# Loads paced at the start, latent scores moved ahead of a transpose, and the last tile of an attention and ternary FFN kernel worked in halves

**Profile.** How to read it: one execution, slowest core, us unless ns; L and a number is a source line. 1 busy time by engine, 2 the same in 40 slices (tenths; PEclk the granted TensorE clock), 3 DMA queues, 4 the chain that set the end, 5 groups by cost and what they waited for, 6 DMA issues and landing times.

```text
span 1337.5 us, 31173 instructions; the slowest of 8 cores (1332.6 to 1337.5 us)
## 1 busy us (share of the span) xinstructions
PE 1278.4 (96%) x10923; PEld 841.0 (63%) x10952; DVE 704.2 (53%) x1428; ACT 362.8 (27%) x1032; POOL 338.5 (25%) x396
## 2 busy tenths in 40 slices
PE   5999999999999999999998899999999999999993
PEld 4554444454444999999964566666666666666751
DVE  3577666111111111112266567888887887777774
ACT  1430000000010100001112354545444554444432
POOL 0072121110110101100000234444444444434322
PEclk9999999999999999999998999999999999999997
DMA  5532122331331331313283233222332323332101
GB/s 175 158 119 59 47 92 57 108 102 48 102 95 47 103 103 41 96 54 99 84 245 127 97 107 95 91 72 98 102 102 87 100 84 104 105 93 84 49 18 48
DMA packets 96712, 123.59 MB, mean 92 GB/s; under 512 B 5552, under 2 KB 74928, under 8 KB 96304
## 3 DMA queue, kind: packets, MB, share of 16 engines
q1 hardware_dynamic: 44720, 94.32, 23.2%
q10 hardware_dynamic: 51840, 27.27, 6.8%
HBM read 83.17 MB, written 38.40 MB: 91 GB/s over the span
## 4 chain that ended last, share of the span: by engine, by line
PE 87%; DVE 5%; issue 4%; ACT 2%; DMA 1%; SPq 0%; DVEq 0%; ACTq 0%; POOL 0%; POOLq 0%
PE pp L560 27%; PE pp L564 15%; PE pp L942 15%; PE pp L865 5%; PE pp L824 4%; PE pp L924 4%; PE pp L967 4%; PE pp L712 3%; PE pp L882 3%; PE pp L726 1%; PE pp L659 1%; PE pp L630 1%; DMA xr<-x 1%; PE pp L551 1%; DVE small L1015 1%
## 5 line engine op out<-in xcount | busy, mean ns | idle before, releaser
L1714 POOL TENSOR_SCALAR Pb<-Pb,small,gls 128x256 f32<-128x256 f32 x240 | 166.8, 706 | 290.8 <-DVE small L1274 290.2
L560 PE MATMUL pp<-T,S 128*128 128x512 f32 x384 | 169.0, 592 | 1.5 <-DVE T L1069 1.3
L560 PEld LDWEIGHTS pp<-T,S 128*128 128x128 f32 x384 | 72.8, 190 | 93.4 <-issue 93.4
L1100 DVE SCALAR_TENSOR_TENSOR stage<-pp,U 128x512 f32<-128x512 f32 x72 | 49.8, 691 | 154.0 <-PE pp L560 88.9
L942 PE MATMUL pp<-wob,mix 128*128 128x512 f32 x256 | 126.7, 608 | 0.0
L942 PE MATMUL pp<-woa,mix 128*128 128x512 f32 x256 | 125.7, 605 | 0.0
L1579 ACT ACTIVATE Pb<-pp,small 128x256 f32<-128x256 f32 x240 | 112.5, 477 | 30.9 <-DVE small L1266 30.3
L1590 ACT COPY PTb<-pp 128x512 f32<-128x512 f32 (+1 forms) x128 | 66.8, 574 | 171.4 <-PE pp L882 171.0
L1676 POOL TENSOR_TENSOR S<-raw 128x512 f32<-128x512 f32 x8 | 10.1, 1268 | 344.9 <-DMA raw<-wv 192.3
L1096 DVE SCALAR_TENSOR_TENSOR U<-pp,s 128x512 f32<-128x512 f32 x24 | 16.6, 691 | 149.9 <-PE pp L560 77.8
L865 PEld LDWEIGHTS pp<-lpr,Gp 128*128 128x128 f32 x640 | 80.1, 191 | 23.8 <-issue 22.4
(11 more groups left out here) (139 smaller groups left out, 2111.5 us busy)
## 6 DMA issues: line engine op xcount, KB each, us to landing
xr<-x SPq DMA_DIRECT2D x16, 512.0 KB, 3.7
q_d<-stage ACTq DMA_DIRECT2D x32, 256.0 KB, 2.3
k_d<-stage ACTq DMA_DIRECT2D x32, 256.0 KB, 2.3
v_d<-stage ACTq DMA_DIRECT2D x32, 256.0 KB, 2.3
kring<-k_d SPq DMA_DIRECT2D x16, 512.0 KB, 5.1
grb<-gr_d SPq DMA_DIRECT2D x32, 256.0 KB, 4.3
vring<-v_d SPq DMA_DIRECT2D x16, 512.0 KB, 3.5
qring<-q_d SPq DMA_DIRECT2D x16, 512.0 KB, 5.7
```

What stands on the lines that cost most here:

```text
L560: i = E.matmul(bank, left[:, k], right[:, k], start=opens and k == 0, stop=k == 3, skip_group_check=True)
L1100: E.scalar_tensor_tensor(out, psum[bank], 0.125 if u < 4 else 1.0, part[:], OP.mult, OP.add).then_inc(done, 1)
L1714: E.tensor_scalar(probs(H)[:, 0:n], probs(H)[:, 0:n], col(c_r + H % 16), gl_s[:, t, H % 16:H % 16 + 1], OP.mult, OP.mult).then_inc(g_sc, 1)
```

**Starting point.**

| what | value |
|---|---|
| time, median of 3 runs | 1339.19 us (1338.59 to 1360.07) |
| the profiled execution's own time | 1339.1 us |
| its span, slowest core | 1337.5 us (the cores: 1332.6 to 1337.5) |
| PE (TensorE matmul) busy | 1278.4 us, 96% |
| DVE (VectorE) / ACT (ScalarE) / POOL (GpSimd) busy | 704.2 / 362.8 / 338.5 us |
| PE busy in 0 to 20 us, 20 to 40 us | 7.87, 15.89 us |
| PE busy in 1290 to 1310 us, 1310 to 1338 us | 19.07, 6.67 us |
| mean granted TensorE clock, share of full speed: whole span / 1310 to 1338 us | 0.989 / 0.71 |
| chain that ended last | PE 87%, DVE 5%, issue 4%, ACT 2%, DMA 1% |

**Computes.**

```python
x = x + layernorm(attention(layernorm(x)))
x = x + layernorm(ffn(layernorm(x)))

def attention(h):                      # 1024 wide, 16 heads of 64
    Q, K, V = h @ wq, h @ wk, h @ wv
    local = window_attention(Q, K, V)  # each token sees 256 keys
    GQ = h @ wgq                       # 8 latent heads of 64
    GK, GV = pool(h @ wgk), pool(h @ wgv)   # means of 32 tokens: 64 latents
    lp = softmax(mask(GQ @ GK.T / 8))       # "latent scores"
    rem = (lp @ GV) @ r_out_w
    return (sigmoid(Q . gate_l) * local + sigmoid(Q . gate_r) * rem) @ w_out

def ffn(h):                            # per token: scale, round, ternary weights
    s = 127 / max(max(abs(h)), 1e-5)
    return (clip(round(h * s), -128, 127) / s) @ (tern * weight_scale).T + bias
```

**Patch.** It has three parts. At the start, the constant `eps` is written by VectorE and no longer loaded; `x` tile 1 is issued ahead of weight blocks 1 to 3, and SyncE waits for landed loads before it issues more; VectorE handles tiles 0 to 3 strictly one after another, statistics then rows. In slot 0 the first half of the latent scores of tile 14 (4 of 8 products) runs between the two score steps, ahead of `transpose_latents(13)`, and is no longer after `transpose_p`. At the end, the last tile's projection result is copied earlier, two steps of tiles 13 and 14 are moved behind those of tile 15, the whole numbers `kq` of tile 15 are written in two halves, their transposes go to two banks, the FFN product starts after the first half, the statistics of its first half run before the second half is there, and the last norm, residual sum (now on VectorE, before on GpSimd) and store go by halves on two queues.

```diff
@@ -288,6 +288,10 @@
 
             return 32 if bk < 7 else 0
+
+        def shift(e):
+
+            return col(64 if e == NT - 1 else c_sh + e % 2)
 
...
@@ -371,12 +375,14 @@
             load_x(0)
             E.dma_start(out=ident[:], in_=ident_h).then_inc(d_id, 16)
-            E.dma_start(out=eps, in_=eps_h).then_inc(d_id, 16)
             load_wa(0)
+            load_x(1)
+            E.wait_ge(d_x[0], 16)
             load_wa(1)
-            load_x(1)
             load_wa(2)
+            E.wait_ge(d_wa[0], 16)
             load_wa(3)
+            E.wait_ge(d_x[1], 16)
             for t in range(2, 10):
...
@@ -536,9 +542,12 @@
                     E.wait_ge(v_y1, NT - 2)
                     load_xs(NT - 1)
-                store_y(f)
-            for i in range(2):
-                E.wait_ge(d_y[i], 16 * 8)
+                if f < NT - 1:
+                    store_y(f)
+            E.wait_ge(v_last, 1)
+            E.dma_start(out=y_h[128 * (NT - 1):, 0:512], in_=yo[1][:, 0:512]).then_inc(d_y[1], 16)
+            E.wait_ge(d_y[0], 16 * 8)
+            E.wait_ge(d_y[1], 16 * 9)
 
...
@@ -946,24 +955,31 @@
             def transpose_k(e, half, pairs):
                 E.wait_ge(a_pt, pairs)
-                if half:
+                last = e == NT - 1
+                if last:
+                    E.wait_ge(a_kq, NT + half)
+                    E.wait_ge(v_gt, NSLOT)
+                elif half:
                     E.wait_ge(a_kT, 2 * e + 1)
                 else:
                     E.wait_ge(a_kq, e + 1)
                     E.wait_ge(v_idb, 1)
                 for r in range(4):
                     c = 4 * half + r
-                    i = E.matmul(psum[4][:, 128 * r:128 * (r + 1)], kq[:, 128 * c:128 * (c + 1)],
+                    i = E.matmul(psum[4 + half * last][:, 128 * r:128 * (r + 1)], kq[:, 128 * c:128 * (c + 1)],
                                  ident_b[:], start=True, stop=True)
                 i.then_inc(p_kT, 1)
 
             def ffn(f, half):
-                E.wait_ge(a_kT, 2 * f + 2)
+                split = f == NT - 1 and half == 0
+                E.wait_ge(a_kT, 2 * f + 2 - split)
                 if f <= NT - 2 - half:
                     E.wait_ge(a_ao, min(2 * f + 4 + half, 2 * NT))
                 else:
                     E.wait_ge(v_z, 2 * f - 1 + half)
                 for ic in range(8):
+                    if split and ic == 4:
+                        E.wait_ge(a_kT, 2 * f + 2)
                     i = E.matmul(psum[7 - half], kT[:, ic], tern[:, ic, 512 * half:512 * (half + 1)],
...
@@ -976,20 +992,21 @@
                     scores(2 * P)
                     if P == 0:
+                        late_scores(14, 0)
                         transpose_latents(13)
                     scores(2 * P + 1)
                 if 2 <= P < NSLOT + 2:
                     values(P - 2)
                 if drain:
                     transpose_p(P - 1, 2 * f + 2 if c == 0 and f >= 0 else 0)
-                if t == 0:
+                if 1 <= P < NC:
                     late_scores(14 + P // 2, P % 2)
                 if P in (3, 5):
                     transpose_latents(13 + P // 2)
                 if 0 <= w < NT:
                     out_proj(w, half, k)
                     out_proj(w, half, k + 1)
-                if c == 3 and 0 <= e < NT:
+                if c == 3 and 0 <= e < NT and P != NSLOT + 3:
                     transpose_k(e, 0, min(2 * P - 1, 2 * NSLOT))
...
@@ -997,10 +1014,13 @@
                 if c == 0 and 0 <= f < NT:
                     ffn(f, 0)
-                if c == 3 and 0 <= e < NT:
+                if c == 3 and 0 <= e < NT and P != NSLOT + 3:
                     transpose_k(e, 1, min(2 * P, 2 * NSLOT))
                 if 0 <= w < NT:
                     out_proj(w, half, k + 3)
+                if P == NSLOT + 3:
+                    transpose_k(e, 0, 2 * NSLOT)
+                    transpose_k(e, 1, 2 * NSLOT)
                 if c == 2 and 0 <= f < NT:
...
@@ -1075,11 +1095,13 @@
 
             E.memset(col(c_d), 1.0).then_inc(v_one0, 1)
-            ln_stats(0)
-            ln_rows(0)
-            ln_stats(1)
-            ln_stats(2)
-            for t in range(1, NT):
+            E.memset(eps, 1.0e-5).then_inc(v_one0, 1)
+            for t in range(4):
+                ln_stats(t)
+                ln_rows(t)
+            ln_stats(4)
+            ln_stats(5)
+            for t in range(4, NT):
                 ln_rows(t)
...
@@ -1331,6 +1353,12 @@
                                        OP.mult, OP.add).then_inc(v_z, 1)
 
+            def last_shift(f):
+                E.wait_ge(a_rs4, f + 1)
+                chained(E.scalar_tensor_tensor(col(c_nb + 3), col(c_mv + 6), -1.0,
+                                               col(c_rs + 3), OP.mult, OP.mult))
+                E.tensor_tensor(col(c_nb + 3), col(c_nb + 3), shift(f), OP.add).then_inc(v_nb4, 1)
+
             for P in range(NC * (NT + 3) + 1):
...
@@ -1341,8 +1369,11 @@
                     chained(i)
                     aggregate(1).then_inc(v_var2, 1)
-                if c == 1 and second:
+                if c == 1 and second and f != NT - 2:
                     ffn_out(f, 0)
+                if P == NC * NT + 9:
+                    E.wait_ge(v_z, 2 * f + 1)
+                    bn(3, z[f % 2], 0)
                 if c == 3 and second:
...
@@ -1372,17 +1403,23 @@
                 if c == 2 and first:
                     quantize(e)
+                if c == 2 and f == NT - 2:
+                    last_shift(f - 1)
+                    ffn_out(f, 0)
                 if c == 3 and second:
                     E.wait_ge(v_z, 2 * f + 2)
-                    bn(3, z[f % 2], 0)
+                    if f < NT - 1:
+                        bn(3, z[f % 2], 0)
                     chained(bn(3, z[f % 2], 1))
                     aggregate(3).then_inc(v_var4, 1)
-                if c == 0 and f >= 1:
-                    E.wait_ge(a_rs4, f)
-                    chained(E.scalar_tensor_tensor(col(c_nb + 3), col(c_mv + 6), -1.0,
-                                                   col(c_rs + 3), OP.mult, OP.mult))
-                    E.tensor_tensor(col(c_nb + 3), col(c_nb + 3), col(c_sh + (f - 1) % 2), OP.add
-                                    ).then_inc(v_nb4, 1)
+                if c == 0 and f >= 1 and f != NT - 2:
+                    last_shift(f - 1)
+
+            for half in range(2):
+                hs = slice(512 * half, 512 * (half + 1))
+                E.wait_ge(a_n4, NT + half)
+                E.tensor_tensor(yo[1][:, hs], yo[1][:, hs], y1[(NT - 1) % 3][:, hs], OP.add
+                                ).then_inc(v_last, 1)
 
...
@@ -1447,9 +1484,8 @@
                 send(u, j, 0, 1, stage[4], d_c12)
 
-            E.wait_ge(v_one0, 1)
+            E.wait_ge(v_one0, 2)
             E.activation(col(c_s), col(c_d), AF.Ln)
-            E.wait_ge(d_id, 32)
             rs1(0)
...
@@ -1600,25 +1636,44 @@
                 if e:
                     E.wait_ge(p_kT, 2 * e)
-                E.activation(kq[:], ub[:], AF.Copy, bias=-MAGIC).then_inc(a_kq, 1)
+                for hs in ((slice(0, 512), slice(512, D)) if e == NT - 1 else (slice(0, D),)):
+                    E.activation(kq[:, hs], ub[:, hs], AF.Copy, bias=-MAGIC).then_inc(a_kq, 1)
 
             def kT_out(e, half):
                 E.wait_ge(p_kT, 2 * e + half + 1)
                 if e:
                     E.wait_ge(p_f, 2 * e)
-                E.copy(kT[:, 4 * half:4 * half + 4], psum[4].rearrange("p (c n) -> p c n", n=128)
+                E.copy(kT[:, 4 * half:4 * half + 4], 
+                       psum[4 + half * (e == NT - 1)].rearrange("p (c n) -> p c n", n=128)
                        ).then_inc(a_kT, 1)
+
+            def last_factor(g):
+                E.wait_ge(v_var4, g + 1)
+                if g:
+                    E.wait_ge(a_n4, g)
+                rsqrt(3, a_rs4)
+
+            def normal(g):
+                E.wait_ge(v_nb4, g + 1)
+                if g >= 2:
+                    E.wait_ge(d_y[g % 2], 16 * (g // 2))
+                for half in range(2) if g == NT - 1 else [None]:
+                    hs = slice(0, D) if half is None else slice(512 * half, 512 * (half + 1))
+                    E.activation(yo[g % 2][:, hs], z[g % 2][:, hs], AF.Identity,
+                                 scale=col(c_rs + 3), bias=col(c_nb + 3)).then_inc(a_n4, 1)
 
             for P in range(NC * (NT + 3) + 2):
                 t, c = divmod(P, NC)
                 w, e, g = t - 1, t - 2, t - 4
                 live, drain = P < NSLOT, 1 <= P < NSLOT + 1
-                if c == 0 and 0 <= w - 1 < NT:
+                if c == 0 and 0 <= w - 1 < NT - 1:
                     attn_out(w - 1, 1)
                 if c == 2 and 0 <= w < NT:
                     attn_out(w, 0)
                 if c == 3 and 0 <= e < NT:
                     whole_numbers(e)
+                if P == NSLOT + 3:
```

(33 more changed lines are left out.)

**Forecast.** TensorE, busy for 96% of the span, was taken as the bound, with only its idle time to win: 6.5 us at the start, 2.8 in slot 0, 5.4 at the end, together 14.7, giving 1324.5 us (1319 to 1331 in 8 cases of 10).

**Outcome.** The edit saved 0.79% of the run time.

| | before | changed |
|---|---|---|
| time, median | 1338.89 us (1338.39 to 1360.07) | 1328.39 us (1327.67 to 1545.22) |
| ratio, 95% interval | | 0.9921 (0.9908 to 0.9935) |
| spans of the cores | 1332.6 to 1337.5 us | 1324.2 to 1327.0 us |

The kernel is 10.5 us faster; 14.7 us were forecast.

A forecast was written before the change was run, and what follows sets the result against it.

The forecast's parts named there:

- The start: Up to about tile 3: earlier weights and tile 1 rows were to save 6.5 us, carried to the end.
- pacing of loads: At the start: with fewer bytes ahead, the last weight block was to land near 15.5 us; no separate gain given.
- VectorE's order: At the start: VectorE's wait for x tile 2 before writing tile 1's rows was said to cost PE 2.95 us.
- Slot 0: Four products taking about 3.5 us were to fill PE's 4.26 us wait before a transpose; 2.8 us gain remained.
- The end: Last tiles: residual, half-wise kq, statistics, norm, sum and store were together to save 5.4 us.
- the residual: At the end: no longer behind tile 14's 0.75 us `ffn_out`, and with an earlier copy, 1.5 us saved.
- From `kq` to the FFN product: At the end: half-wise `kq` and a second bank were to save about 2 us of transpose waiting, 1.2 us net.
- the slow clock: At the end: FFN matmuls still at 0.43 us each were to take back part of about 2 us, leaving 1.2.
- The earlier statistics: At the end: half of the last statistics goes ahead, saving 0.65 us.
- The halved norm, sum and store: At the end: halved norm and sum, the sum on VectorE, were to save 1.7 us, half a store 0.3 us.

**Why the prediction was right in its direction and range, and wrong about slot 0.**

**The main cause of the measured gain** is the two ends of the span, where TensorE stood idle: in the mean of 8 cores the start (up to the first product with 512 columns) is 5.8 us shorter and the end (behind the last output projection) 4.7 us. At the start it is VectorE's new order that does it: with the old order alone put back (statistics of tile 2 ahead of the rows of tile 1) the kernel took 1334.48 us rather than 1328.39, and its start was longer by 4.9 of the 5.8 us.

**What bounds the kernel** was read rightly: TensorE is busy 96% of the time before and after, and only its waits could be won. The forecast of 1324.5 us was 3.9 us too low; the measured 1328.39 lies in the range of 1319 to 1331.

**The start** was forecast at 6.5 us and gave 5.8 in the mean (7.6 on core 0, the slowest in both profiles). The size was near, the reason given for most of it was not. "With fewer bytes ahead of it the last weight block should land near 15.5 us" was put on the pacing of loads. With all loads issued as before, and of the three changes to the start only `eps` and VectorE's order kept, the kernel took 1328.31 us and the last weight block was used at 15.66 us on core 0: the pacing gives nothing. What brings that block in sooner is the missing load of `eps`: in the mean of 8 cores it landed at 16.5 us before, at 15.4 in the changed kernel, at 15.3 without the pacing, and at 16.4 with the pacing but `eps` loaded again. Core 0, from which the forecast was read, was the latest of the 8 (18.8 us), and its `eps` too had landed last of all (9.5 us, on the others 6.0 to 8.6).

VectorE's order, which the forecast named as 2.95 us of PE's waiting, is worth 4.9 us in the mean of 8 cores, as the clock is lost with the wait: on core 0, after 3.15 us of waiting, the products of tile 1 took 5.13 us, without it 3.81. That core's start was only 3.6 us longer with the old order, since its last weight block landed 1.1 us sooner in that run. The load of `eps` is worth 1.0 us of the start (32.8 against 31.8 us to the same place), though the first rows had waited over 2 us for it, as the last weight block ends tile 0 in either case. Each put back alone, the three parts give 4.9, 1.0 and 0 us, near the 5.8 of all together.

**Slot 0** is the step that failed: a gain of 2.8 us was forecast, and the move costs 1.5 us in the mean of 8 cores. With it alone undone, four cores at a granted clock of 0.991 to 0.993 ran 1.8 us shorter than the same cores of the changed kernel (1323.8 against 1325.6 us). The forecast took a wait of 4.26 us before a transpose in slot 0 as free room for 3.5 us of products (the first half of the latent scores of tile 14), less 0.7 us for a softmax chain with less to hide behind. On core 0 the waits of PE between the first scores and the first output projection were 6.9 us before and 7.4 us after (the sum of the waits in the timeline); only their places changed:

- The moved products need a bank that ScalarE empties only behind tile 13's exponentials. In ScalarE's timeline of the changed kernel the copy stands directly behind them:

```profile
718.98 0.26 ACT L1562 ACTIVATE gtmp<-gtmp 128x64 f32<-128x64 f32 x1 [7.38 <-DVE lp L1195]
719.15 0.56 ACT L1563 ACTIVATE lp<-lp 128x448 f32<-128x448 f32 x1
719.61 0.56 ACT L1577 COPY lpT<-pp 128x512 f32<-128x512 f32 x1
```

  The transposes that it copies had ended by 717.4 us. The Trainium skill, "PSUM — Partial Sum Buffer", section "Engine vs sequencer instructions", says that the ScalarE, VectorE and GpSimd queues are strictly first in, first out; the trace agrees, with a copy over 2 us behind its data. So PE waited 2.32 us more.
- In that wait the clock fell. The four products took 6.59 us at a granted clock of 0.55, near the 1.2 GHz level, where they take 3.70 at 1.00, which is 2.4 GHz. The Trainium skill, "TensorE: Matmul & The Clock Gate", Part 1, gives exactly these two levels, the lower one after idling; the trace agrees. The group ran slowly before too (6.46 us), but there it stood behind the transpose and now it stands ahead of it: the transpose began 9.2 us after the first scores (717.51 to 726.75 us), before the change 4.8 us after them (724.49 to 729.25).
- Those products had covered the softmax chain of slot 0. Without them PE waited 0.20, 1.43 and 0.82 us for it, the clock fell a second time, and the next group took 5.40 us rather than 3.70. This 1.7 us is nearly all of the loss on core 0, where the stretch grew from 35.4 to 37.2 us: the four groups took 19.4 us, before 17.6.

One swap on ScalarE, the copy ahead of the exponentials, shows the first two points: the products ran at once and in 3.70 us, the stretch fell from 36.3 to 33.1 us, and the kernel took 1326.72 us. Even then the move gives 1.6 us (on the same four cores 34.5 with slot 0 as before, 32.9 with the move and the swap), not the 2.8 of the forecast. The exposed softmax chain takes the rest: on core 0 PE waited 3.5 us between that transpose and the next group (0.96, 1.30, 0.38 and 0.82), where with slot 0 as before it waited 0.75.

**The end** was forecast at 5.4 us. Done alone on the kernel before, it gave 5.6 us (1335.5 to 1329.9 in the mean of 32 core spans each, all at a granted clock of 0.985 or more, on one chip). That the sum fits is in part luck, as its terms came out differently. They are read from the timeline of core 0 and were not tested one by one. From the last output projection on: the residual begins 0.4 us sooner rather than 1.5, since ScalarE copies `kT` of tile 14 (1301.67 us) ahead of the factor that the residual waits for, which starts at 1302.15 though its input was ready at 1301.62. From `kq` to the FFN product 1.9 us are saved (4.33 against 2.45), and the slow clock takes back only 0.15 (the 16 records last 5.50 us) where 0.8 had been set aside. The earlier statistics shorten their own step by 0.6 us, near the 0.65 forecast, but 0.36 of it is lost right behind: from one small VectorE instruction to the next it is 0.62 us (1321.24 to 1321.86) in place of 0.26, on all 8 cores, and why was not isolated. The halved norm, sum and store give 1.9 (6.74 against 4.83), forecast at 2.0. Together this is 4.3 us, of the 4.4 that core 0 gained in this stretch.

**Left over:** between the start and slot 0 the cores lost 0.2 to 1.4 us, 0.7 in the mean; on core 0 one more wait of 0.48 us for ScalarE's copy to `stage` is most of it. Between the first and the last output projection 1.4 us were won (545.7 to 544.3). The end alone does not bring this (545.5), and none of the other parts put back alone takes all of it away: 544.2 to 544.3 with the old VectorE order, the old loads or the old slot 0, 544.8 with `eps` loaded. On cores 1 and 2, the two longest there before (546.9 and 546.7 us), the granted clock in the first 64 us of this stretch was 0.97 before, and on core 1 it was 1.00 after; on core 0 it was 1.00 before too. The rest was not isolated.

**What to carry to other kernels.**

A wait is not room for other work until that work's own inputs and its output bank are traced through every engine's order: here the filler stood behind a copy that another engine did late. Ask also what the moved work was hiding at its old place, since that wait comes back. Where a wait of TensorE goes away, count the slower matmuls behind it as well, and where several parts of a start are changed together, expect that one of them may carry nearly all of it.

**What was not expected of the hardware.**

- Pacing the first loads changed nothing in when the last ones were there: x tile 2 was read by VectorE at 17.42 us with paced loads and at 17.39 with all issued at once. Only x tile 1, issued and waited for earlier, came sooner.
- A load of 512 bytes, `eps`, went with a delay of all that followed it. In the kernel before it was issued at 2.0 us and landed at 6.0 to 9.5 us, and the core where it landed last also had its last weight block last (18.8 us; the others 15.3 to 17.1). Without it and unpaced, the block landed at 14.7 to 15.8 us on every core; with it and paced, at 16.1 to 16.8. Whether pacing narrows the spread beside a loaded `eps` was not isolated.
- The clock fell without a long wait. In the changed kernel the longest single one behind slot 0's transpose was 1.43 us, in the kernel with the swap 1.30 us, with short bursts of matmuls between; the granted clock was then 0.68 and 0.67 for the next group.
- The cores' starts had differed by 4.3 us (35.5 to 39.8); in the changed kernel they differ by 1.1. With the old VectorE order alone put back they differ by 2.7 (35.6 to 38.4), though x tile 2 landed within 1.8 us on them: the order that waits for a landing load passes the scatter of loads on to TensorE. In the kernel before, with `eps` loaded and nothing paced, x tile 2 had landed within 3.5 us.
